# A transformer block's MLP: two elementwise operations change engines, a bias product and a weight block change shape

### What is the reference?

```python
shortcut = x
... # attention in windows: out
x1 = shortcut + out
h = _ln(x1, norm2_g, norm2_b)
h = jax.nn.gelu(h @ fc1_w + fc1_b, approximate=False)
h = h @ fc2_w + fc2_b
return x1 + h
```

### What does the change do?

Centring of a unit moves from GpSimd to VectorE, and the low half of the tokens from VectorE to GpSimd, with the factor 4096 (`SX`) folded into the deviation, so that the low half is a plain subtraction. VectorE now waits for GpSimd's low half before it adds the residual. The bias of the second layer, before two one-row products, is one product over two rows (high and low part). The third block of the first layer, before two pairs of products with 128-column weights (half of them zeros) over 448 and 336 tokens, is two pairs with 64-column weights over 448 tokens each, each pair's output on its own half of the partitions; the two share 112 tokens, and the second layer reads the second half one chunk later.

```diff
         def half_variance(part):
             v = sqsum2[:, part, :]
-            return nc.vector.tensor_scalar(v, v, -0.5 / C, -0.5 * EPS, ALU.mult, ALU.add)
+            return nc.vector.tensor_scalar(v, v, -0.5 / (C * SX * SX), -0.5 * EPS / (SX * SX), ALU.mult, ALU.add)
...
-        def mlp_centre(pool, u, par):
-            wait(pool, s_mxn, done(u - 2))
-            nc.gpsimd.tensor_tensor(xc[par][:, :, :], x_of(u), spread(of_unit(nmean2, u)), ALU.add).then_inc(s_mxc, 1)
+        def mlp_centre(engine, queue, u, par):
+            wait(queue, s_mxn, done(u - 2))
+            engine.tensor_tensor(xc[par][:, :, :], x_of(u), spread(of_unit(nmean2, u)), ALU.add).then_inc(s_mxc, 1)
...
-            nc.scalar.activation(htok[slot][:, :, 0:C], mxn[slot % 2][:, :, :], ACT.Copy, scale=SX).then_inc(s_mhi, 1)
-
-        def mlp_low(dve, u, slot):
-            dve.wait_ge(s_mhi, done(u))
-            nc.vector.scalar_tensor_tensor(htok[slot][:, :, C:2 * C], mxn[slot % 2][:, :, :], SX,
-                                           htok[slot][:, :, 0:C], ALU.mult, ALU.subtract).then_inc(s_mlo, 1)
+            nc.scalar.activation(htok[slot][:, :, 0:C], mxn[slot % 2][:, :, :], ACT.Copy).then_inc(s_mhi, 1)
+
+        def mlp_low(engine, queue, u, slot):
+            queue.wait_ge(s_mhi, done(u))
+            engine.tensor_tensor(htok[slot][:, :, C:2 * C], mxn[slot % 2][:, :, :], htok[slot][:, :, 0:C],
+                                 ALU.subtract).then_inc(s_mlo, 1)
... # GpSimd, MLP stage
-                if fresh(t + 5):
-                    mlp_centre(pool, t + 5, 1 - par)
...
                     mlp_scale(pool, t + 4, par)
+                if fresh(t + 3):
+                    mlp_low(nc.gpsimd, pool, t + 3, (slot + 3) % DEEP)
... # TensorE, MLP stage
-                    for k in range(2):
-                        lo, hi = (0, HTOK) if k == 0 else (HTOK, TOK)
-                        col = WF1B + k * FULL
-                        for m, wt in enumerate((wh, wl)):
-                            i = nc.tensor.matmul(banks[3 * par + 2][:, 0:hi - lo], wt[:, col:col + FULL], hT_of(slot, lo, hi),
-                                                 start=(k == 0 and m == 0), stop=(k == 1 and m == 1), skip_group_check=True)
+                    for m, wt in enumerate((wh, wl)):
+                        for k in range(2):
+                            lo = k * (TOK - HTOK)
+                            i = nc.tensor.matmul(banks[3 * par + 2][k * GP:(k + 1) * GP, 0:HTOK], wt[:, WF1B:WF1B + GP],
+                                                 hT_of(slot, lo, lo + HTOK), start=(m == 0), stop=(m == 1), skip_group_check=True)
...
-                    nc.tensor.matmul(y, ones[:, :], b2r[:, 0, :, :].rearrange("o c n -> o (c n)"), start=True, stop=False,
-                                     skip_group_check=True)
-                    nc.tensor.matmul(y, ones[:, :], b2r[:, 1, :, :].rearrange("o c n -> o (c n)"), start=False, stop=False,
+                    nc.tensor.matmul(y, ones[:, :], b2r[:, :, :].rearrange("o c n -> o (c n)"), start=True, stop=False,
                                      skip_group_check=True)
...
-                            i = nc.tensor.matmul(dst, a[:, r, at:at + FULL], wt[:, j, :], start=False, stop=(m == 5),
+                            i = nc.tensor.matmul(dst, a[:, r, at + (j == 2) * PT:at + (j == 2) * PT + FULL], wt[:, j, :], start=False, stop=(m == 5),
... # VectorE, MLP stage
-                if fresh(t + 3):
-                    mlp_low(dve, t + 3, (slot + 3) % DEEP)
+                if fresh(t + 5):
+                    mlp_centre(nc.vector, dve, t + 5, 1 - par)
...
                 if exists(t - 1):
+                    if fresh(t + 3):
+                        dve.wait_ge(s_mlo, done(t + 3))
                     dve.wait_ge(s_y, done(t - 1))
```

More of the change, by code:

```diff
@@ L130, in swin_block_kernel @@
         b2t = sb("b2t", [PT, C], f32)
-        b2r = sb("b2r", [1, 2, CH, C], f16)
-        ones = sb("ones", [1, FULL], f16)
+        b2r = sb("b2r", [2, CH, C], f16)
+        ones = sb("ones", [2, FULL], f16)
+        b2p = sb("b2p", [2, 2, C], f16)
         idt = sb("idt", [FULL, FULL], f16)
@@ L339, in swin_block_kernel @@
         wpsum = sba("wpsum", [HL, 1], f32)
+        pick = sba("pick", [2, 2], f32)
         bs_h = sba("bs_h", [AP_, 4, COLS], f16)
@@ L493, in step @@
                     for u in range(FRONT):
-                        mlp_centre(pool, u, u % 2)
+                        mlp_centre(nc.gpsimd, pool, u, u % 2)
                 if exists(t - 2):
@@ L959, in step @@
                     nc.vector.memset(ones[:, :], 1.0)
-                    b2 = b2t[0:1, :].unsqueeze(1).to_broadcast([1, CH, C])
-                    link(nc.vector.tensor_scalar(b2r[:, 0, :, :], b2, SWT, None, ALU.mult))
-                    nc.vector.scalar_tensor_tensor(b2r[:, 1, :, :], b2, SWT, b2r[:, 0, :, :], ALU.mult, ALU.subtract)
+                    link(nc.vector.tensor_scalar(b2p[:, 0, :], b2t[0:2, :], SWT, None, ALU.mult))
+                    link(nc.vector.scalar_tensor_tensor(b2p[:, 1, :], b2t[0:2, :], SWT, b2p[:, 0, :], ALU.mult, ALU.subtract))
+                    for k in range(2):
+                        link(nc.vector.tensor_scalar(b2p[:, k, :], b2p[:, k, :], pick[:, k:k + 1], None, ALU.mult))
+                    nc.vector.tensor_tensor(b2r[:, :, :], b2p[:, 0:1, :].to_broadcast([2, CH, C]),
+                                            b2p[:, 1:2, :].to_broadcast([2, CH, C]), ALU.add)
                 if exists(t + 1):
@@ L997, in step @@
                 if isinstance(t, int) and UNITS + 2 <= t < UNITS + 2 + FRONT:
-                    mlp_low(dve, t - UNITS - 2, t - UNITS - 2)
+                    mlp_low(nc.vector, dve, t - UNITS - 2, t - UNITS - 2)
                 if exists(t + 1):
@@ L1007, in prepare_weights @@
                 nc.vector.tensor_scalar(lorow[:, :], lorow[:, :], SQ / (SX * SWT), None, ALU.mult)
+                nc.vector.tensor_copy(pick[:, :], idt[0:2, 0:2])
                 for g in range(G):
```

### What does the profiler show before the change?

One profiled execution on the slowest core, in us unless ns is written; L12 is line 12 of the kernel. 1 busy time (PEld: TensorE's weight loads), 2 busy tenths in 40 slices (PEclk: granted clock), 3 DMA queues, 4 the chain that ended last, 5 costly groups with the idle time before them and its releaser, 6 DMA issues. The chain is left out here.

```text
span 1007.4 us, 45258 instructions
## 1 busy us (share of the span) xinstructions
PE 938.5 (93%) x16004; PEld 754.1 (75%) x16004; DVE 899.8 (89%) x2004; ACT 765.1 (76%) x1736; POOL 788.0 (78%) x984
## 2 busy tenths in 40 slices
PE   1489999999999999999999999999999589999998
PEld 0268888888888888888888888888888446666665
DVE  6768999999999999999999999999897579999997
ACT  1368888888888888888888888888887445555554
POOL 6358888888888888888888888888886677777772
PEclk9999999999999999999999999999999679999999
DMA  2023222222222222222222222222222035555555
GB/s 58 16 71 81 73 77 66 71 78 74 75 66 70 77 76 75 66 70 76 75 76 66 69 76 76 77 68 70 73 65 64 17 74 119 118 112 120 118 112 109
DMA packets 139237, 77.32 MB, mean 77 GB/s; under 512 B 105923, under 2 KB 138980, under 8 KB 139190
## 3 DMA queue, kind: packets, MB, share of 16 engines
q1 hardware_dynamic: 138870, 76.62, 31.5%
q10 hardware_dynamic: 320, 0.07, 0.0%
HBM read 10.48 MB, written 9.63 MB: 20 GB/s over the span
## 5 line engine op out<-in xcount | busy, mean ns | idle before, releaser
L464 POOL TENSOR_TENSOR pl<-p 113x294 f16<-113x294 f32 x512 | 348.5, 692 | 53.7 <-ACT p L561 42.6
L901 DVE TENSOR_REDUCE rowmax<-banks 113x12 f32<-113x588 f32 x256 | 192.7, 753 | 45.3 <-PE banks L716 44.8
L733 PE MATMUL banks<-Qh,KAg 128*128 128x147 f16 x2048 | 218.4, 228 | 0.0
L561 ACT ACTIVATE p<-banks 113x294 f32<-113x294 f32 x512 | 207.7, 419 | 12.1 <-PE banks L733 9.3
L733 PEld LDWEIGHTS banks<-Qh,KAg 128*128 128x128 f16 x2048 | 167.0, 97 | 31.4
L749 PE MATMUL banks<-Vb,p 113*128 113x36 f16 x3072 | 183.7, 180 | 0.9 <-POOL pl L464 0.9
L749 PE MATMUL banks<-Vb,pl 113*128 113x36 f16 x1536 | 169.2, 180 | 0.0
L749 PEld LDWEIGHTS banks<-Vb,p 113*128 113x128 bf16 x3072 | 161.9, 97 | 1.1 <-POOL pl L464 1.1
L701 PE MATMUL banks<-bs_h,idt 113*128 113x294 f16 x512 | 146.8, 294 | 10.4 <-DVE rowmax L901 2.4
L1130 ACT ACTIVATE gel<-banks 128x448 f32<-128x448 f32 (+1 forms) x192 | 90.9, 511 | 83.3 <-PE banks L1161 82.7
L701 PE MATMUL banks<-bt_h,idt 113*128 113x294 f16 x512 | 148.5, 290 | 3.4 <-DMA Qh<-mT 3.0
(11 more groups left out here) (151 smaller groups left out, 2705.2 us busy)
## 6 DMA issues: line engine op xcount, KB each, us to landing
Qh<-QAB SPq DMA_DIRECT2D x192, 98.0 KB, 2.2
Vb<-Vn SPq DMA_DIRECT2D x256, 54.0 KB, 2.0
xres<-in_x SPq DMA_DIRECT2D x64, 147.0 KB, 2.2
KAh<-KA SPq DMA_DIRECT2D x192, 49.0 KB, 1.9
out_y<-ybuf SPq DMA_DIRECT2D x64, 147.0 KB, 2.4
Qh<-mT SPq DMA_DIRECT2D x128, 4.6 KB, 2.2
hT_all<-htok_all SPq DMA_TRANSPOSE x48, 3.0
hT_all<-in_weights SPq DMA_DIRECT2D x1, 278.9 KB
```

What stands on the lines that cost most here:

```text
L464: nc.gpsimd.tensor_tensor(pl[p % 4][:, :, :, 0:N].rearrange("p a w n -> p (a w) n"), p32[p % 4][:, :, :, 0:N].rearrange("p a w n -> p (a w ...
L561: nc.scalar.activation(p32[p % 4][:, :, :, 0:N].rearrange("p a w n -> p w a n"), src, ACT.Exp, scale=1.0 / SB).then_inc(s_exp, 1)
L733: i = nc.tensor.matmul(bank[:, w * COLS:(w + 1) * COLS], KAg[upar][:, 2 * p + w, :, :].rearrange("p g n -> p (g n)"), Qh[upar][:, level, : ...
L901: nc.vector.tensor_reduce(rowmax[:, 2 * p:2 * p + 4, :].rearrange("p (k w) a -> p k (w a)", k=2), sc[0:AP_, :, 0:2 * COLS].rearrange("p k ...
```

### How fast was the old version?

| | |
|---|---|
| median of 3 runs | 1009.28 us (1006.49 to 1010.89) |
| span of the profiled execution | 1007.4 us |
| busy: TensorE (PE), VectorE (DVE) | 938.5 (93%), 899.8 (89%) us |
| busy: ScalarE (ACT), GpSimd (POOL) | 765.1 (76%), 788.0 (78%) us |
| MLP stage | from about 800 us to the end |

### Did it help?

New time over old: 1.0035, so close to no change.

The change makes the kernel slightly slower: 1011.68 us against 1009.14 us (medians of 20 runs each), a ratio of 1.0035 with a 95% interval of 1.0026 to 1.0044. The profiled execution has a span of 1010.6 us (1007.4 before).

A forecast was written before the change was run, and what follows sets the result against it. VectorE was taken to bound the MLP stage at 3.02 us a unit. Saving 0.09 us on each of 62 units gives 5.6 us, and 1009.3 less 5.6 gives 1003.7 us; forecast 1004 us, range 982 to 1026.

The forecast's parts named there:

- within 0.5%: Class of outcome for the whole kernel: time within 0.5% of before, chance 0.24; faster had 0.44, slower 0.32.
- the limit and the mechanism: MLP stage: VectorE sets the pace at 3.02 us a unit; VectorE and GpSimd hold each other up at SBUF.
- TensorE's savings: MLP stage: bias product and 64-column block take some 0.15 to 0.4 us a unit off TensorE, buying almost nothing.
- two pairs of rows: MLP against attention stage: low half 1.05 against 0.587 us, GpSimd's scaling 1.32 against 0.751 us.
- the saving of 0.09 us a unit: MLP stage: VectorE's own work falls from 0.587 to 0.50 us, over 62 units 5.6 us.
- an unchanged hold: MLP stage: about 0.46 us hold of VectorE stays, as GpSimd's low half arrives where its centring did.
- The other side that was named: MLP stage: GpSimd's low half runs after the third split, VectorE waits 0.79 us; about 1024 us, no chance of its own.

### Why was the prediction wrong?

The forecast was 1004 us, some 5.6 us faster than the kernel before. The measured time, 1011.7 us, is 0.35% (0.26 to 0.44%) slower: it lies inside the wide range of 982 to 1026 us, but it moved the other way, and the class it fell in, within 0.5%, had been given the lowest chance, 0.24.

**What sets the time.** The main cause of the loss is that GpSimd's low half is the longer operation to have in VectorE's way. VectorE paces the MLP stage, and one of its operations with two inputs in SBUF is held up in every unit by the GpSimd operation that lies across it; the hold is what it takes beyond its own time. Before, that was GpSimd's centring, 0.75 us alone, and VectorE's low half took 1.05 us for its own 0.50; now it is GpSimd's low half, 0.81 us alone, and VectorE's centring takes 1.13 us for its own 0.50. The hold went from 0.55 to 0.63 us and the cycle of a unit from 3.02 to 3.10 us; over the 52 units that run at this pace that is 4.0 us. The two operations moved alone, with TensorE's products as before, give the same cycle (3.10 us) and the ratio 1.0023 (1.0011 to 1.0036). With GpSimd's low half cut by one chunk of seven (0.73 us alone), that operation as it runs beside VectorE, VectorE's centring and the cycle each fell by 0.09 us, and the kernel took 1006.6 us, 0.9984 of the kernel before, where the whole change gave 1.0035. So a GpSimd operation of 0.73, 0.75 and 0.81 us alone goes with a cycle of 3.00, 3.02 and 3.10 us. With the low half cut to one element, centring took 0.50 us and the kernel 982.7 us.

**Right: the limit and the mechanism.** VectorE was named as the limit and TensorE's savings as worth next to nothing there: TensorE's part alone gave 0.12% (0.01 to 0.23%) and left the cycle at 3.02 us; its trace shows 0.8 us of gain, in the last seven units. That the two engines hold each other up at SBUF was read from two pairs of rows and is borne out by a memset of 0.84 us on GpSimd in place of the low half, which writes and does not read: VectorE's centring and splits kept their own length beside it, and the kernel took 983.9 us. The Trainium skill, page SBUF - State Buffer, section Who interferes with whom, states that a VectorE instruction with two SBUF inputs contends with a GpSimd instruction that reads SBUF; the trace agrees. VectorE's residual, which has one of its inputs in PSUM, is not held: 495 ns beside GpSimd's scaling in the kernel before and in the changed one.

**Wrong: the saving of 0.09 us a unit.** The step that failed is "VectorE's own work falls by some 0.09 us a unit (0.587 to 0.50)". The 587 ns was the time of the low half in the attention stage, where GpSimd's centring is still running when it starts, so that figure held part of the hold it was meant to be free of. Alone the low half takes 0.50 us, and the kernel before shows it itself at its end, once GpSimd has no centring left. Its lines, in the attention stage (GpSimd, VectorE) and at the end (VectorE):

```profile
407.38 0.75 POOL L279 TENSOR_TENSOR xc<-xres,nmean 112x336 f32 x1
...
407.90 0.59 DVE L315 SCALAR_TENSOR_TENSOR xtok<-xn,xtok 112x336 f16<-112x336 f32 x1
...
990.30 0.50 DVE L252 SCALAR_TENSOR_TENSOR htok_all<-xn,htok_all 112x336 f16<-112x336 f32 x1
```

With GpSimd's centring cut to one element the low half took 0.51 us. The saving was nothing, where 62 units by 0.09 us, 5.6 us, were forecast.

**Wrong: an unchanged hold.** The forecast had a hold of 0.46 us that stays. It was 0.55 us, as the low half's own time is 0.50 and not 0.587, and it grew to 0.63 us. The forecast's own rows gave 0.75 us for a GpSimd operation of the centring's shape and 0.79 us for the low half, which takes 0.81 us alone in the changed kernel:

```profile
809.97 0.81 POOL L253 TENSOR_TENSOR htok_all<-sq,htok_all 112x336 f16<-112x336 f32 x1
```

This difference, 0.06 us alone and 0.077 us in the cycle, gave the result its sign. The count of units was also too high, 62 for 52 that run at the pace of the steady cycle.

**The other side that was named** was a low half that misses its place and runs only behind the third split, at 1024 us. It did not happen: the low half starts in the first split, like the centring before it, and the new wait of VectorE before the residual costs no idle time between 850 and 950 us. It shows once in the changed kernel, 0.72 us near the end; a kernel without this wait was not tried.

**What stays open.** The longer cycle makes 4.0 us, but the medians are 2.5 us apart (2.3 us with the two operations moved alone). In the two traced executions the start of the stage gives 1.00 us back; but the fifth residual comes anywhere from 826.1 to 829.7 us in five traces, with and without the move (826.7 in one without it), so it is not shown that the change does this. TensorE's part gained 0.8 us at the end of the stage while the two operations stayed in place, and 0.02 to 0.08 us once they had moved (the last seven units take 17.93 us with the old products, 17.85 and 17.91 in two executions with the new). In all three of these the last low half of GpSimd lies across the splits and takes 2.2 to 2.3 us. That this is what eats the gain is read from the traces and was not tested by itself.

### What carries over to other kernels?

Before moving an operation between VectorE and GpSimd, list which operations of both read two inputs from SBUF: here a swap of one for one moved the hold and did not remove it, and its size followed the length of the GpSimd operation in the way (0.55 us for one of 0.75, 0.63 us for one of 0.81). Take an operation's own time from records in which the other engine is idle, not from a mean. Removing an operation paid: with centring taken into the first layer's weights the kernel took 982.2 us (ratio 0.9731, 0.9709 to 0.9753), and there TensorE's shorter products paid too, about 20 us against the same kernel with the old ones (1002.0 us).

### What did the runs show of the hardware?

- A memset of 900 f32 columns on GpSimd (0.84 us) left VectorE's two-input operations at their own 0.50 us, while a reading GpSimd operation of 0.81 us alone stretched one by 0.63 us.
- The holding is two-sided. GpSimd's low half, 0.81 us alone, takes 1.20 us when it starts inside VectorE's first split. Its scaling takes 0.74 us alone and 1.2 to 1.4 us when it starts beside the first of two back-to-back splits (902.35 to 903.74 us, the splits ending at 903.13): as its end shows, it got in behind the second.
- Before and after the change the end of the scaling also stretches VectorE's next split of 448 columns, 0.75 us for its own 0.62; the two kernels have this 0.13 us alike. Without the centring and with the low half on VectorE the split keeps 0.63 us, and TensorE is busy all the time.
- Two products with 64-column weights and outputs on different halves of the partitions start together and take 0.22 us for 448 columns, one with 128-column weights 0.19 us. The Trainium skill, page TensorE: Matmul & The Clock Gate, section Why this matters for your kernels, has a row on products with less than 128 output rows, which run side by side on different column groups; the trace agrees for two of 64.
